# One image pipeline, every step in a new order, and 57 idle-time matmuls of identity rows

**Trace summary.** How to read it: one execution, slowest core, us unless ns; L and a number is a source line. 1 busy time by engine, 2 the same in 40 slices (tenths; PEclk the granted TensorE clock), 3 DMA queues, 4 the chain that set the end, 5 groups by cost and what they waited for, 6 DMA issues and landing times.

```text
span 372.1 us, 7611 instructions; the slowest of 8 cores (359.6 to 372.1 us)
## 1 busy us (share of the span) xinstructions
PE 292.2 (79%) x2946; PEld 231.2 (62%) x2946; DVE 211.7 (57%) x446; ACT 179.2 (48%) x377; POOL 98.3 (26%) x119
## 2 busy tenths in 40 slices
PE   0547877386986999788988999799898897869474
PEld 0424565274755887667875879586677674747353
DVE  6654252884496575546559459567665462646232
ACT  1812335015424335668556553569564466453920
POOL 6111299897778323000110011000102002000000
PEclk9999769766799599699999899769999996985665
DMA  6896799852385007000160072600004314370001
GB/s 171 107 274 141 200 282 297 264 174 86 88 176 126 22 2 130 19 2 18 53 106 8 18 116 74 108 3 2 18 2 91 74 35 74 60 146 2 0 2 32
DMA packets 24398, 33.50 MB, mean 90 GB/s; under 512 B 9748, under 2 KB 21481, under 8 KB 24362
## 3 DMA queue, kind: packets, MB, share of 16 engines
q1 hardware_dynamic: 24362, 33.01, 38.5%
HBM read 28.15 MB, written 4.84 MB: 89 GB/s over the span
## 4 chain that ended last, share of the span: by engine, by line
PE 49%; issue 10%; SPq 10%; DVE 10%; ACT 7%; DMA 7%; POOL 6%; DVEq 0%; POOLq 0%; ACTq 0%
SPq L630 8%; PE banks L1072 5%; PE banks L810 5%; PE banks L797 4%; PE banks L1025 3%; POOL xs L740 3%; PE banks L1034 3%; PE banks L835 3%; DMA stack<-kept 3%; PE banks L1060 3%; PE banks L823 3%; PE banks L1063 3%; ACT p L1259 2%; PE banks L831 2%; DVE mx L1463 2%
## 5 line engine op out<-in xcount | busy, mean ns | idle before, releaser
L1463 DVE TENSOR_REDUCE mx<-banks 128x4 f32<-128x788 f32 (+1 forms) x48 | 45.2, 971 | 27.0 <-PE banks L810 26.5
L1360 DVE TENSOR_REDUCE mxn<-banks 128x6 f32<-128x768 f32 (+2 forms) x48 | 38.0, 826 | 18.0 <-PE banks L823 17.9
L1259 ACT ACTIVATE p<-banks 128x788 f32<-128x788 f32 (+1 forms) x48 | 37.6, 820 | 11.6 <-PE banks L797 11.3
L740 POOL TENSOR_TENSOR xs<-xs 112x896 f32<-112x896 f32 x18 | 37.7, 2094 | 9.7 <-DMA xs<-in_x_dram 9.7
L1184 ACT ACTIVATE p<-banks 128x394 f32<-128x394 f32 (+2 forms) x48 | 27.4, 610 | 20.1 <-PE banks L835 20.0
L768 POOL TENSOR_TENSOR pieces<-rest,pieces 128x591 bf16<-128x591 f32 x8 | 10.5, 1315 | 97.4 <-ACT pieces L1084 97.4
L810 PE MATMUL banks<-stack 96*128 96x197 bf16 (+1 forms) x192 | 28.1, 296 | 10.1 <-DMA stack<-kept 8.1
L797 PE MATMUL banks<-stack 104*128 104x197 bf16 (+1 forms) x192 | 28.7, 295 | 7.7 <-ACT stack L1084 5.4
L1341 DVE TENSOR_REDUCE part<-xs 112x14 f32<-112x448 f32 (+1 forms) x24 | 23.1, 964 | 18.3 <-POOL xs L746 14.0
L810 PEld LDWEIGHTS banks<-stack 96*128 96x128 bf16 (+1 forms) x192 | 20.9, 127 | 15.3 <-issue 7.8
L797 PEld LDWEIGHTS banks<-stack 104*128 104x128 bf16 (+1 forms) x192 | 20.2, 125 | 13.4 <-ACT stack L1084 7.0
(11 more groups left out here) (209 smaller groups left out, 628.6 us busy)
## 6 DMA issues: line engine op xcount, KB each, us to landing
xs<-in_x_dram SPq DMA_DIRECT2D x24, 784.0 KB, 9.6
stack<-kept SPq DMA_DIRECT2D x64, 73.9 KB, 3.9
kept<-pieces SPq DMA_DIRECT2D x24, 147.8 KB, 2.4
stack<-kept SPq DMA_DIRECT2D x16, 147.8 KB, 3.8
out_dram<-y SPq DMA_DIRECT2D x8, 96.0 KB
p<-in_L_ffn_Wqkv_dram SPq DMA_DIRECT2D x1, 432.0 KB
out_dram<-y SPq DMA_DIRECT2D x8, 51.8 KB
p<-in_L_attn_w_attn_dram SPq DMA_DIRECT2D x1, 288.0 KB
```

Of the source, the lines that this page charges most:

```text
L740: pool.tensor_tensor(x_rows[:, 0:XF // 2], x_rows[:, 0:XF // 2], x_rows[:, XF // 2:XF], ALU.add).then_inc(pool_done, 1)
L1259: act.activation(probs[0:rows, 4 * (n % 3):4 * (n % 3) + 4, :], tiles(f"st2_{n}", i, rows)[:, :, 0:T], ACT.Exp, scale=SC2).then_inc(act_do ...
L1360: dve.tensor_reduce(dst, scores, AX.X, ALU.max, negate=True).then_inc(dve_done, 1)
L1463: dve.tensor_reduce(mx[0:rows, n // 3, 4 * (n % 3):4 * (n % 3) + 4], tiles(f"mx2_{n}", i, rows)[:, :, 0:T], AX.X, ALU.max).then_inc(dve_do ...
```

**Timings so far.**

| what | value |
|---|---|
| measured, median of 3 | 371.85 us |
| the profiled execution: its own time | 373.88 us |
| its span on the slowest core (5) | 372.1 us |
| spans of the 8 cores | 359.6 to 372.1 us |
| TensorE busy | 292.2 us (79%) |
| VectorE busy | 211.7 us (57%) |
| ScalarE busy | 179.2 us (48%) |
| GpSimd busy | 98.3 us (26%) |
| DMA over the span | 33.50 MB, mean 90 GB/s |
| chain that ended last | PE 49%, issue 10%, SP queue 10%, DVE 10%, ACT 7%, DMA 7%, POOL 6% |
| mean granted TensorE clock | 0.865 on core 5, 0.865 to 0.910 over the cores |

**Task.**

```python
pooled = x.reshape(Bb, Cc, n, K, n, K).sum(axis=(3, 5))
out = jnp.einsum('bcij,ce->bije', pooled, channel_weights)
...
h = jnp.concatenate([cls_tok broadcast, h], axis=1)          # 64 x 197 x 192
h = h + attn(_layernorm(h))   # 12 heads of 16, causal mask, softmax, projection
h = h + ffn(_layernorm(h))    # 8 low-rank experts, top 2 of them, added to qkv;
                              # then attention over 12 heads without a mask, projection
```

**Change tried.**

`PLAN` gets new starts for all steps, so that all queues are sorted anew, and `SLOTS` new banks. Nearly all steps are the same instructions as before. The old plan starts at 0, the new one at about 520; its last step begins at 31871 in place of 32394. New too is `FILLS`: in front of 18 of the TensorE steps, once their PSUM banks are free and before their data are waited for, 57 matmuls in all are issued that multiply `ident_b` with 512 columns of identity rows, in bf16, into the step's own bank. The step's first real matmul overwrites what they leave. Last, loads of three weight groups are queued behind an x tile that has to wait for a free buffer.

```diff
 PLAN = {
...
-    "load2": (42, 98, 1344, 2179, 4347, 5129, 8707, 10032),
+    "load2": (520, 625, 1260, 3070, 3989, 6277, 6801, 9359),
...
-    "store": (14594, 16568, 20280, 23227, 24966, 28988, 31812, 32394),
-    "load_cen": (28,),
-    "load_wa": (0,),
-    "weights_a": (205,),
-    "weights_b": (296,),
-    "weights_c": (49,),
-    "weights_d": (240,),
+    "store": (14192, 16606, 18838, 24359, 24992, 30329, 30879, 31871),
+    "load_cen": (590,),
+    "load_wa": (527,),
+    "weights_a": (1525,),
+    "weights_b": (1560,),
+    "weights_c": (548,),
+    "weights_d": (1658,),
...
-    "halves1": (None, None, 3526, 5055, 5803, 6887, 7615, 8309),
+    "halves1": (None, None, 4447, 5851, 6781, 8047, 8619, 10084),
...
-    "newton_a1": (6069, 8518, 11315, 15062, 17390, 21947, 24507, 26605),
-    "newton_b1": (6132, 8581, 11378, 15125, 17465, 22010, 24570, 26680),
+    "newton_a1": (6350, 7701, 9545, 15393, 17664, 22610, 22402, 25500),
+    "newton_b1": (6413, 7785, 9608, 15456, 17727, 22862, 22477, 25563),
...
-    "pooled": (1912, 4217, 5196, 6842, 9200, 10451, 10591, 11752),
+    "pooled": (2448, 3896, 5647, 7210, 7879, 9677, 11553, 12076),
...
-    "cen_turn": (1022,),
+    "cen_turn": (1600,),
...
@@ SLOTS @@
...
+FILLS = {
+    ('cen_turn', 0): 12,
+    ('mix_fold', 0): 2,
+    ('pooled', 0): 4,
+    ('spread', 0): 3,
+    ('mx1_0', 0): 2,
+    ('spread', 1): 1,
+    ('st1_0', 1): 2,
+    ('pooled', 4): 2,
+    ('mx2_1', 0): 1,
+    ('pooled', 6): 1,
+    ('mt2', 0): 1,
+    ('v2', 6): 2,
+    ('mx2_5', 5): 5,
+    ('mt2', 5): 1,
+    ('mx2_1', 6): 2,
+    ('mt2', 6): 1,
+    ('st2_2', 7): 2,
+    ('out2', 7): 13,
+}
...
             def claim(i, step, after=()):
 
                 wanted = free_at(i, step)
+                if FILLS.get((step, i), 0):
+                    for engine, value in sorted(wanted.items()):
+                        pe.wait_ge(done[engine], value)
+                    for _ in range(FILLS[step, i]):
+                        pe.matmul(place(step, i)[:, 0:BK], ident_b[:], ident_b[:].unsqueeze(1).broadcast_to([128, 4, 128]),
+                                  start=True, stop=True, skip_group_check=True)
                 for r in after:
                     wanted[ENGINE[r]] = max(wanted.get(ENGINE[r], 0), at(i, r))
```

More of the change, by code:

```diff
@@ L61 @@
 PLAN = {
[9 rows of a table removed]
-    "store": (14594, 16568, 20280, 23227, 24966, 28988, 31812, 32394),
-    "load_cen": (28,),
-    "load_wa": (0,),
-    "weights_a": (205,),
-    "weights_b": (296,),
-    "weights_c": (49,),
-    "weights_d": (240,),
[12 rows of a table removed]
-    "masks": (0,),
[3 rows of a table removed]
-    "scaled": (2571, 5206, 7176, 8036, 11992, 14895, 16245, 20801),
[11 rows of a table removed]
-    "stats": (6790, 9292, 11817, 16099, 17893, 22472, 25151, 27097),
-    "moments": (6970, 9363, 11888, 16282, 17964, 22621, 25222, 27168),
-    "token_var": (7000, 9502, 11918, 16312, 17994, 22725, 25252, 27198),
@@ L109 @@
[L109 to L116, removed]
@@ L117 @@
-    "weighted": (7932, 10757, 14660, 17523, 19080, 23743, 25916, 27968),
[13 rows of a table removed]
[L131 to L138, removed]
[12 rows of a table removed]
-    "hidden": (6735, 9205, 11762, 15981, 17838, 22417, 25096, 27042),
@@ L152 @@
[L152 to L157, removed]
[15 rows of a table removed]
-    "weight_pads": (0,),
-    "pads": (200,),
-    "mix_rows": (1735,),
@@ L176 @@
-    "out_rows": (2941,),
-    "turned_q": (3490,),
-    "turned_k": (3650,),
-    "turned_v": (4227,),
-    "turned_p": (3085,),
-    "turned_r": (3810,),
-    "pooled": (1912, 4217, 5196, 6842, 9200, 10451, 10591, 11752),
-    "tokens": (2167, 4505, 5835, 7108, 9450, 10696, 11995, 16116),
-    "spread": (2522, 5157, 7086, 7922, 11922, 14817, 16183, 20769),
[11 rows of a table removed]
-    "route": (7570, 10228, 13963, 16870, 18623, 23154, 25584, 27602),
-    "hwt": (8038, 10953, 14771, 17614, 19134, 23842, 25983, 28022),
[17 rows of a table removed]
@@ L215 @@
-    "cen_turn": (1022,),
-    "fold": (1149,),
-    "mix_fold": (1635,),
-    "out_fold": (2769,),
-    "turn_q": (3336,),
-    "turn_k": (3480,),
-    "turn_v": (4073,),
-    "turn_p": (2931,),
-    "turn_r": (3624,),
[9 rows of a table added]
+    "store": (14192, 16606, 18838, 24359, 24992, 30329, 30879, 31871),
[5 more added lines that the diff above has]
+    "weights_d": (1658,),
[12 rows of a table added]
+    "masks": (790,),
[3 rows of a table added]
+    "scaled": (3065, 4808, 6558, 8506, 9784, 14994, 17030, 21253),
[11 rows of a table added]
@@ new lines @@
+    "stats": (6796, 8260, 10175, 16260, 18210, 23681, 23949, 25949),
+    "moments": (6867, 8343, 10282, 16331, 18355, 23827, 24182, 26020),
+    "token_var": (6897, 8385, 10462, 16361, 18460, 23932, 24212, 26050),
+    "normal": (7355, 8571, 10994, 16461, 18560, 24032, 24354, 26150),
+    "rtop": (7759, 9666, 11462, 17309, 19080, 24584, 25054, 26755),
+    "rkeys": (8193, 9767, 11603, 17357, 19128, 24707, 25102, 26803),
+    "rneg": (7957, 9750, 11586, 17340, 19111, 24690, 25085, 26786),
+    "rmark": (8215, 9821, 11637, 17379, 19150, 24729, 25124, 26825),
@@ new lines @@
+    "rpick": (8326, 9884, 11717, 17555, 19200, 24779, 25218, 26898),
+    "rinv": (8095, 9866, 11699, 17537, 19217, 24796, 25235, 26915),
+    "rcomb": (8368, 10061, 11814, 17577, 19240, 24819, 25258, 26938),
+    "weighted": (8402, 10241, 11894, 17599, 19262, 24841, 25280, 26960),
[13 rows of a table added]
+    "result": (14129, 16543, 18775, 24296, 24929, 30266, 30816, 31808),
+    "centre": (1502,),
+    "cen_turned": (1640,),
+    "folded": (2030,),
+    "blocks": (2070,),
+    "pooled_rows": (2563, 4011, 5762, 7325, 8041, 9834, 11670, 12566),
@@ new lines @@
+    "squares": (2704, 4566, 6186, 7630, 8287, 10164, 12609, 17532),
+    "deviation_cols": (2862, 4735, 6359, 8084, 8876, 10372, 14953, 17873),
[12 rows of a table added]
+    "hidden": (6693, 8190, 10089, 16100, 18006, 23462, 23764, 25894),
+    "xt_high": (7530, 9392, 11172, 17040, 18860, 24346, 24631, 26331),
+    "xt_low": (7492, 9354, 11134, 17002, 18822, 24385, 24593, 26293),
+    "logits": (7730, 9605, 11434, 17284, 19055, 24546, 25029, 26703),
+    "rexp": (7979, 9772, 11608, 17470, 19133, 24712, 25151, 26831),
+    "hwt_rows": (8596, 10523, 12322, 17797, 19785, 25112, 25944, 27197),
@@ new lines @@
+    "weight_rows": (8635, 10562, 12361, 17836, 19824, 25075, 25983, 27160),
[15 rows of a table added]
+    "weight_pads": (1320,),
+    "pads": (1030,),
+    "mix_rows": (2253,),
+    "out_rows": (3906,),
+    "turned_q": (4091,),
+    "turned_k": (4451,),
+    "turned_v": (4266,),
+    "turned_p": (4381,),
+    "turned_r": (4206,),
+    "pooled": (2448, 3896, 5647, 7210, 7879, 9677, 11553, 12076),
+    "tokens": (2619, 4371, 6057, 7545, 8202, 10079, 11727, 17391),
+    "spread": (2903, 4776, 6526, 8180, 9655, 14906, 16923, 21221),
[11 rows of a table added]
@@ L224 @@
+    "route": (7620, 9495, 11324, 17174, 18945, 24436, 24919, 26593),
+    "hwt": (8517, 10467, 12216, 17698, 19729, 25019, 25884, 27104),
[17 rows of a table added]
+    "cen_turn": (1600,),
+    "fold": (1703,),
+    "mix_fold": (2163,),
+    "out_fold": (3736,),
+    "turn_q": (4001,),
+    "turn_k": (4291,),
+    "turn_v": (4131,),
+    "turn_p": (4211,),
+    "turn_r": (4081,),
 }
@@ L230 @@
     "mix_fold": (0,),
-    "out_fold": (4,),
-    "turn_q": (6,),
-    "turn_k": (0,),
-    "turn_v": (4,),
-    "turn_r": (2,),
-    "turn_p": (6,),
-    "pooled": (0, 2, 1, 6, 4, 7, 2, 0),
-    "tokens": (0, 2, 0, 6, 2, 3, 1, 2),
-    "spread": (0, 0, 7, 6, 0, 5, 3, 7),
[11 rows of a table removed]
-    "route": (0, 6, 1, 0, 4, 4, 4, 6),
-    "hwt": (7, 3, 4, 0, 2, 4, 4, 6),
[17 rows of a table removed]
+    "out_fold": (6,),
+    "turn_q": (0,),
+    "turn_k": (6,),
+    "turn_v": (2,),
+    "turn_r": (7,),
+    "turn_p": (0,),
+    "pooled": (0, 7, 6, 5, 2, 1, 4, 2),
+    "tokens": (0, 4, 5, 2, 0, 1, 4, 7),
+    "spread": (0, 2, 6, 2, 2, 4, 2, 2),
[11 rows of a table added]
+    "route": (3, 3, 2, 1, 0, 2, 6, 6),
+    "hwt": (6, 2, 3, 1, 2, 7, 7, 4),
[17 rows of a table added]
+}
[18 more added lines that the diff above has]
+    ('out2', 7): 13,
 }
```

**Forecast.** Fixed-order queues bound the kernel: plan length plus what the chip adds. First store 161 us, plus 193 to the last, minus 2, plus 5 for end and metric, about 357; plus 2 for buffers: 359 us, range 349 to 369.

**After the run.** Faster: a run takes 2.8% less time than it did.

The changed kernel took 363.84 us (median of 4, 360.02 to 365.93) beside 372.21 us for the kernel before (370.29 to 375.23). The ratio is 0.972, 95% interval 0.964 to 0.980: 8.4 us faster. Measured again on another occasion it gave 366.07 beside 373.39 us, 0.976 (0.967 to 0.985). The profiled execution had 360.02 us, the fastest of the first four, and a span of 358.3 us. The medians here include some slower executions that the ratios leave out, so a ratio can differ from the quotient of two medians.

What follows compares the result with a forecast made beforehand.

Steps and rivals of the forecast that it cites:

- The first store comes at 161 us.: First image's store: planned at 141.9, begun 2.6 us early, plus 16 to 25 us slip, gives 155 to 164, say 161.
- some 9 us of slip: Before the first store: GpSimd's half sum of image 2's second tile, due at 35.3, ran at 44.4; new plan has 44.5.
- The term for the start: First TensorE step: new plan begins at 16.0 us, real start was 13.4, so 2.6 us early.
- From there to the last store it takes 193 us, less 2 for the last projection.: First to last store: new plan 176.8 us, old 178.0, measured 194.6, so 193 or so; last projection 2 us less.
- The last projection gains 2 us by its clock.: Kernel's end: 13 fills hold up the clock; projection took 4.2 us, against 1.95 for the same matmuls earlier.
- The other fills lie in waits and cost little.: Fills elsewhere: mostly in waits; at some 0.2 to 0.4 us each they can delay a late product by a microsecond.
- The price of 0.2 to 0.4 us for one fill: TensorE fills outside the last projection: assumed cost of each, able to delay a late product by a microsecond.
- VectorE's elementwise steps beside GpSimd's stay long.: Before first store: steps planned at 0.6 to 0.8 us, measured 3.4 and 2.9; new plan still has one at 0.84.
- The strongest way to the other side: Pooling phase: tighter packing, slow VectorE steps, late weights block queues; first store slips 38 us, 375 us total; slower 0.08.

**Why the prediction was right, and where it missed.**

The forecast was 359 us, 349 to 369; measured were 363.8 us, and 366.1 in a repetition. Direction and range held. The forecast gain of 13 us was half again as large as the measured 8.4. Some luck is in the single terms: they were read from one execution of the kernel before whose slowest core stored its first image at 174.5 us, where the average of its cores was 168.4, and they fit the profiled execution of the changed kernel, 360.02 us, which was the fastest of four.

**The main cause.** Three things have to come together: the queue of first loads, the new order of the engines (with its banks), and the fills. With nothing but the load queue put back to the old pattern (all weights ahead of image 2's first x tile) the changed kernel is at 0.997 of the kernel before instead of 0.972 and 0.976, and its first store, averaged over the cores, is at 167.2 us instead of 156.0 and 158.8. On the slowest core GpSimd then gets that tile at 45.8 us instead of 33.6. VectorE's in-order queue stands for 9.1 us in front of its pooling, and TensorE waits 8.0 us for a bank that VectorE would have read next; seven of the eight cores wait more than 5 us there. The load queue and the fills in the old order gave 0.990, not clear of 1. The load queue alone, in the old order, gave 0.996; there TensorE waits 3.1 and 1.7 us on the slowest core for the weights that now come later. And without the fills the new order with its new loads gave 0.991, about a third of the gain. So nearly the whole gain hangs on the load queue, and 1.5% to 1.9% of the time hangs on the fills besides.

**"The first store comes at 161 us."** This step held: 161.7 us on the slowest core, where 174.5 was before. Its reasoning was half right. It said that some 9 us of slip came from an order made for x tiles that weren't there, and that a plan with truer starts takes it away. The late tile was the right thing to look at. But new starts alone don't take the slip away: with them and the old load queue the first store came at 167.2 us, averaged over the cores, against 168.4 before. The prediction also followed the wrong tile. It compared the half sum of image 2's second tile, moved from 35.3 to 44.5 us in the plan; but the new plan puts the third tile first and has its half sum at 35.5, no later than before. This time was met because the tile was loaded 11 us earlier than any tile of image 2 had been (33.6 against 44.4 us on the slowest cores), issued ahead of three weight groups; the next still came at 45.1 us. The term for the start missed as well: the plan was taken to begin 2.6 us early, at 13.4 us, but behind 12 fills the first real product began at 15.6. The Trainium skill, "DMA: Bandwidth & Descriptors", section "Queues, rings and completion order", says that on each SDMA engine descriptors are consumed in ring order. The trace agrees in so far as on the slowest core of the kernel before the first tile of image 2, issued at 37.9 us behind all weights, reached GpSimd at 44.4 us.

**"From there to the last store it takes 193 us, less 2 for the last projection."** This is the step that failed: 193.6 us were measured on the slowest core where the two terms add up to 191, and averaged over the cores this part took 195.3 us before and 195.3 and 196.0 in the changed kernel. Nothing was gained there, though the last projection did get 1.5 us shorter. The lengths of the two plans, 176.8 and 178.0 us, didn't show what the chip makes of them: up to the seventh store the new order is faster (185.4 and 186.1 us against 188.7), but from the seventh to the last it takes 9.9 us where the old one takes 6.6, even with the fills, and 11.6 without them. In front of the last projection the new order leaves 5.6 us without work (the fills lie in it), the old one 2.95. So the 13 fills were counted as a gain on top of an equal order, where in part they make good what the new order loses at its end. In the one profile without fills this whole part took 201.3 us, but that is no measure of the fills: most of its excess lies ahead of the seventh store, where the kernel with only the 13 last fills issues the same instructions and took 5.1 us less.

**"The last projection gains 2 us by its clock."** Mechanism right: averaged over the cores it took 3.9 us without fills and 2.2 us with them in the same order, and on the slowest core 3.6 and 2.2. In the kernel before it took 4.2 us at a granted clock of 0.50 on five cores and 3.6 on one, but 2.2 at 1.00 on two others without any fill, and there is nothing to gain on those. So the average over the cores was 3.6, and the gain 1.5 us instead of 2. In the old order all 57 fills together were worth nothing (1.000), though this projection gained the same 1.5 us there. Twelve fills ahead of the first products took 5.3 us, or 0.44 us each, and 13 at the end 2.98 us, or 0.23 us each. By their lengths these are the two levels of the clock, 1.2 and 2.4 GHz. At the end the granted clock reads 1.00; at the start it reads 1.00 too, which doesn't fit the length, but the four fills at 22.4 us ran at a granted clock of 0.50 and took 0.47 us each. The Trainium skill, "TensorE: Matmul & The Clock Gate", section "Wait — 56ns, not 53.3ns?", gives 427 and 216 ns from start to start for 512 columns while the array is cold and once it is warm, and the trace agrees within 10%.

**"The other fills lie in waits and cost little."** No large cost is seen, and the 31 early ones bring little too: 0.988 against 0.991 without fills. The price of 0.2 to 0.4 us for one fill, which stood in no row of the kernel before, was about right: 0.23 us at the end, 0.44 and 0.47 us at the start. The weights' product at the start took 2.7 us instead of 4.6 behind 12 fills, but it began at 16.4 us where it began at 14.2 before, so it was finished at 19.2 instead of 18.8 us.

**"VectorE's elementwise steps beside GpSimd's stay long."** They did, in part: in the first 160 us the longest of these steps took 2.3 us in the changed kernel and 3.5 us before, and about 0.57 us when undisturbed. The Trainium skill, "GPSIMD Engine Reference", section "1. Specifications", lists that GpSimd's SBUF interfaces are shared with VectorE, with contention for VectorE instructions that have two SBUF inputs. These steps have two such inputs, and the trace agrees: the long ones at 67 us, in both kernels, lie beside work of GpSimd.

**The strongest way to the other side** named late weights in front of in-order queues. They did bind, on the slowest cores by 2.7 us once in the changed kernel, and by 4.8 us in the old order with the new loads, where little gain was left (0.996). In the changed kernel the early tile was worth more.

What stays open: the fills are worth 1.5% to 1.9% of the time in the new order, some 6 us, and the last projection explains 1.7 us of it. Part of the rest may lie between the two chips, for the kernel without fills was measured on one and the repeated changed kernel on the other. Nor is it shown which other part of the new order makes the early tile pay, or what the new banks do, which never ran without the new order. The new order with old loads and no fills wasn't run either, nor the old order with only the 13 last fills.

**What to carry to other kernels.**

When each engine runs a fixed queue, look for the first load that several queues stand behind, and pull it ahead of loads that are needed later. Then judge the load order and the engines' order together: with the fills in place the new loads alone gave 1.0% here (not clear of 0) and the new engine order alone 0.3% (nor that), both together 2.4% and 2.8%. Matmuls that nobody reads can pay where TensorE stands idle directly in front of the last product: here 1.7 us in the new order. Shorter products need not shorten the kernel: in the old order the same 57 fills were worth nothing. Don't compare the lengths of two plans: behind the first store the chip added 17 us to the plan of the kernel before, the plans differed by 1.2 us, and in the measured times, averaged over the cores, that difference was gone.

**What the runs showed that was not expected.**

The last projection of the kernel before ran in 2.22 us on cores 0 and 7, in 4.21 us on five others and in 3.61 on core 3, with the same 2.95 us of idle time in front of it. Cores 0 and 1, from their timelines:

```profile
353.93 2.22 PE L1072 MATMUL banks<-wp,o_t 128*128 128x192 f32 x12 [2.95 <-DVE o_t L1490]
```
```profile
361.40 4.21 PE L1072 MATMUL banks<-wp,o_t 128*128 128x192 f32 x12 [2.95 <-DVE o_t L1490]
```

The granted clock was 1.00 during the first and 0.50 during the second. So the clock there isn't set by that wait alone. On cores of one execution that do the same work, the first store spread from 162.2 to 174.5 us. And six DMA issues of one small weight (48 KB each) held SyncE's queue of DMA issues for 10.1 us on the slowest core of the kernel before and for 6.9 us on that of the changed one, where one x tile fewer stood ahead of them (that this tile is the reason isn't shown):

```profile
4.05 10.07 SPq L630 DMA_DIRECT2D p<-in_L_ffn_Bm_dram  x6
14.16 3.11 SPq L637 DMA_DIRECT2D xs<-in_x_dram  x4
```
```profile
2.94 6.92 SPq L652 DMA_DIRECT2D p<-in_L_ffn_Bm_dram  x6
9.90 0.56 SPq L652 DMA_DIRECT2D cen<-tok_channel_weights_dram  x1
```

Of these two pairs the first is the kernel before, the second the changed one. In the kernel before, the third tile of image 0 was issued behind these at 14.2 us. In the changed one the last two tiles of image 0 were issued at 10.9 us.
